# Overfull experts' operations moved between the splits of expert 0, and more unread products at waits of TensorE

## The edit

Four things change. (1) `tri` is made beside step `RANKS_AT` of expert 0's first half, `rank_over` runs after split 3 of the second half and `name_over` after split 5; before, all stood behind `xt_low(0)`. (2) In the drain of the cross-attention VectorE does its column maximum or its sums ahead of `weigh` in the slots that have one. (3) TensorE's first query product waits for one half of the transposed input at a time. (4) `keep_running`, a product that nobody reads, takes a count: 2 ahead of tile 0 and 1 ahead of tile 3 of expert 0, 2 in the last chain, and 1 at a new place, step 5 of chain 2.

```diff
--- before.py
+++ after.py
@@ -1373,13 +1373,14 @@
                                          in1=x_sb[:, m, :], op0=ALU.mult, op1=ALU.add).then_inc(yc_ok, 1)
 
             for k in range(NSLOT, SPREAD):
-                if NSLOT < k < DRAIN:
+                late = k == NSLOT or k % SJ in (V_MR, V_U)
+                if k < DRAIN and not late:
                     weigh(0, k + 1, k + 1)
                 for m in chains_in(k, 1):
                     chain(m, k - CHAIN_AT[m])
                 if k < DRAIN:
                     slot(0, k, k)
-                if k == NSLOT:
+                if k < DRAIN and late:
                     weigh(0, k + 1, k + 1)
                 for m in chains_in(k, 0):
                     chain(m, k - CHAIN_AT[m])
@@ -1416,6 +1417,9 @@
                     choose(ROUTES_AT[n])
                 for m in SHARES_AT.get(n, ()):
                     shares(m)
+                if n == RANKS_AT:
+                    dve.wait_ge(mats_ok, 2)
+                    dve.tensor_scalar(tri[:], trio[:], 0.0, None, ALU.is_gt).then_inc(over_ok, 1)
                 if n == RANKS_AT + 1:
                     routes(0, MT - 1, "a")
             chain(MT - 1, 15)
@@ -1432,9 +1436,7 @@
                 over_done(dve.scalar_tensor_tensor(out=overe[:], in0=scp[:, MT - 1, NE:2 * NE], scalar=float(TK), in1=eidx[:],
                                                    op0=ALU.is_gt, op1=ALU.mult))
             def rank_over():
-                dve.wait_ge(mats_ok, 2)
-                over_done(dve.tensor_scalar(tri[:], trio[:], 0.0, None, ALU.is_gt))
-                after_over("tri")
+                after_over("overe")
                 over_done(dve.scalar_tensor_tensor(out=counted[:], in0=overe[:].unsqueeze(1).broadcast_to((P, NE, NE)),
                                                    scalar=0.0, in1=tri[:], op0=ALU.is_gt, op1=ALU.mult))
                 after_over("counted")
@@ -1453,6 +1455,10 @@
                 split_h(1, f)
                 if f == 1:
                     find_over()
+                elif f == 3:
+                    rank_over()
+                elif f == 5:
+                    name_over()
 
             def take_gates():
                 dve.wait_ge(gates_pe, 1)
@@ -1546,8 +1552,6 @@
                                   ALU.subtract).then_inc(y_lo_ok, 1)
 
             xt_low(0)
-            rank_over()
-            name_over()
             for z in range(NZ):
                 for f in range(FT):
                     split_z(z, f)
@@ -1606,7 +1610,7 @@
                     pe.wait_ge(pro_ql, t - GT + 1)
                 for dt in range(DT):
                     if t == 0:
-                        pe.wait_ge(pro_trc, DT)
+                        pe.wait_ge(pro_trc, dt + 1)
                     ins = pe.matmul(q_bank(t), wq_sb[:, dt, t * P:(t + 1) * P], xnT[:, dt, :],
                                     start=dt == 0, stop=dt == DT - 1)
                 ins.then_inc(pro_q, 1)
@@ -1771,7 +1775,7 @@
                     done(ins)
                 elif o == 2:
                     if m == MT - 1:
-                        keep_running()
+                        keep_running(2)
                     after_dve("ln1")
                     for dt in range(DT):
                         ins = pe.transpose(bank[:, dt * P:(dt + 1) * P], ln_out_of[r][:, dt * P:(dt + 1) * P], ident[:])
@@ -1786,6 +1790,8 @@
                                             lnT_of[r][:, dt, :], start=dt == 0, stop=dt == DT - 1)
                     done(ins)
                 elif o in (4, 5):
+                    if m == 2 and o == 5:
+                        keep_running(1)
                     after_dve("ksub" if o == 4 else "qsub")
                     for dt in range(DT):
                         ins = pe.matmul(bank, lnT_of[r][:, dt, :], lw_sb[:, 0 if o == 4 else 2, dt, :],
@@ -1844,9 +1850,10 @@
                         ins = pe.matmul(bank[:, 0:NE], lnT_of[r][:, dt, :], wr_sb[:, dt, :],
                                         start=dt == 0, stop=dt == DT - 1)
                     done(ins)
-            def keep_running():
-
-                pe.matmul(scp[:, MT - 2, :], ident[:], lw_sb[:, 0, 0, :], start=True, stop=True)
+            def keep_running(n):
+
+                for _ in range(n):
+                    pe.matmul(scp[:, MT - 2, :], ident[:], lw_sb[:, 0, 0, :], start=True, stop=True)
 
             def h_tile(p, f):
 
@@ -1909,8 +1916,10 @@
                 for m in chains_in(k, 0):
                     chain(m, k - CHAIN_AT[m])
                 for f in BESIDE.get(k, ()):
-                    if f in (0, 3):
-                        keep_running()
+                    if f == 0:
+                        keep_running(2)
+                    elif f == 3:
+                        keep_running(1)
                     h_tile(0, f)
             for n in range(N_BESIDE, 2 * FT):
                 if n < FT:
@@ -2059,7 +2068,7 @@
                 "x2 stats2 aggr2 eps2 ln2 lnT_lo logit top diff index topf oh0 oh1 cnt 1+e w0 w1 gw0 sel gw tw2")
 ROUTE_NO = number("pos_a both_a sum_a slot_a pos_b both_b sum_b slot_b")
 PAIR_NO = number("others step moved_w move kept place0 place1 weight0 weight1 index")
-OVER_NO = number("overe tri counted overi pick0 pick1 pick2 unitf unit")
+OVER_NO = number("tri overe counted overi pick0 pick1 pick2 unitf unit")
 
 
 # ---- launch ----
```

## What the kernel has to compute

```python
def reference(x, ctx, ...):
    x = x + xattn(layernorm(x), ctx)      # 16 heads of 64; softmax(q k^T) v, times tanh(gate)
    x = x + linear_attn(layernorm(x))     # 8 heads of 64; softmax over features of q, over tokens of k
    x = x + moe(layernorm(x))             # below
    return x

def moe(x):
    logits = x @ W_router + b_router
    top_vals, top_idx = top_k(logits, 2)
    weights = softmax of the two, zero elsewhere
    for e in range(8):                    # D_FF = 1024
        h = relu(x @ W1[e] + b1[e])
        y = h @ W2[e] + b2[e]
        out = out + y * weights[:, e] where e was chosen
```

## Baseline

| what | before |
|---|---|
| median of 3 runs | 929.99 us (921.87 to 930.99) |
| profiled execution: its own time, its span | 927.24 us, 925.5 us |
| PE busy | 894.2 us (97%) |
| PEld busy | 782.7 us (85%) |
| DVE busy | 685.6 us (74%) |
| ACT busy | 542.8 us (59%) |
| POOL busy | 594.2 us (64%) |
| granted clock of PE, mean | 0.996 |

### Its profile

One profiled execution on the slowest core, in us unless ns is written; L12 is line 12 of the kernel. 1 busy time (PEld: TensorE's weight loads), 2 busy tenths in 40 slices (PEclk: granted clock), 3 DMA queues, 4 the chain that ended last, 5 costly groups with the idle time before them and its releaser, 6 DMA issues. The chain is left out here.

```text
span 925.5 us, 17222 instructions
## 1 busy us (share of the span) xinstructions
PE 894.2 (97%) x6258; PEld 782.7 (85%) x6258; DVE 685.6 (74%) x1170; ACT 542.8 (59%) x979; POOL 594.2 (64%) x647
## 2 busy tenths in 40 slices
PE   8999999999999999999999999999889998799998
PEld 5568989898898988989898898988778677698997
DVE  6659787877978787797787879676666676867666
ACT  3647666576665766666575665657463442466663
POOL 5649578947957886795796689471000507587775
PEclk9999999999999999999999999999999999899999
DMA  5962223312322331232222122110201422366642
GB/s 166 337 222 70 60 79 81 94 52 79 92 60 80 90 89 51 78 94 63 79 76 61 47 55 67 47 38 1 69 1 62 133 80 69 107 223 228 211 143 80
DMA packets 102803, 88.24 MB, mean 95 GB/s; under 512 B 10032, under 2 KB 98112, under 8 KB 102720
## 3 DMA queue, kind: packets, MB, share of 16 engines
q1 hardware_dynamic: 101952, 85.04, 30.7%
q0 software_dynamic: 768, 2.10, 0.7%
HBM read 67.46 MB, written 19.66 MB: 94 GB/s over the span
## 5 line engine op out<-in xcount | busy, mean ns | idle before, releaser
L1676 PE MATMUL scp<-cn,pt_hi 128*128 128x258 f32 (+1 forms) x832 | 238.9, 287 | 1.5 <-ACT u_sb L900 1.5
L1677 PE MATMUL scp<-cn,pt_hi 128*128 128x256 f32 (+1 forms) x832 | 234.9, 282 | 0.0
L1678 PE MATMUL scp<-cn,pt_lo 128*128 128x258 f32 (+1 forms) x832 | 234.8, 282 | 0.0
L884 ACT ACTIVATE st<-sps 128x512 f32<-128x512 f32 (+1 forms) x208 | 123.6, 594 | 160.1 <-PE sps L1658 160.1
L1166 DVE TENSOR_TENSOR pt_lo<-st,pt_hi 128x512 fp32r<-128x512 f32 (+1 forms) x208 | 199.4, 959 | 14.9 <-ACT pt_hi L893 14.3
L1141 DVE TENSOR_TENSOR st<-st,mbc 128x512 f32<-128x512 f32 (+1 forms) x208 | 161.9, 779 | 40.0 <-ACT mbc L914 39.4
L1658 PE MATMUL sps<-qk_hi,ct_hi 128*128 128x512 f32 (+1 forms) x416 | 168.0, 404 | 3.5 <-DVE cmax L1152 2.6
L1676 PEld LDWEIGHTS scp<-cn,pt_hi 128*128 128x128 f32 (+1 forms) x832 | 156.9, 189 | 10.4 <-DVE pt_lo L1166 2.6
L1658 PE MATMUL sps<-qk_hi,ct_lo 128*128 128x512 f32 (+1 forms) x416 | 164.2, 395 | 0.0
L1677 PEld LDWEIGHTS scp<-cn,pt_hi 128*128 128x128 f32 (+1 forms) x832 | 157.2, 189 | 7.5 <-issue 0.2
L744 POOL TENSOR_TENSOR cn<-raw,zero 128x256 fp32r<-128x256 f32 (+1 forms) x104 | 83.7, 805 | 124.3 <-PE scp L1678 116.0
(11 more groups left out here) (305 smaller groups left out, 1481.6 us busy)
## 6 DMA issues: line engine op xcount, KB each, us to landing
w_raw<-W SPq DMA_DIRECT2D x22, 1024.0 KB, 7.6
raw<-ctx_t SPq DMA_DIRECT2D x96, 128.0 KB, 2.2
raw<-ctx_n SPq DMA_DIRECT2D x96, 128.0 KB, 2.1
raw<-qk_scratch SPq DMA_DIRECT2D x56, 128.0 KB, 2.0
xg_scratch<-zrow SPq DMA_DIRECT2D x32, 128.0 KB, 2.3
yg_scratch<-zrow SPq DMA_DIRECT2D x32, 128.0 KB, 2.3
qk_scratch<-stage_b SPq DMA_DIRECT2D x4, 896.0 KB, 6.3
qk_scratch<-stage_a SPq DMA_DIRECT2D x4, 896.0 KB, 6.8
```

The source lines that it names most:

```text
L884: act.activation(st[0:rows(j), par, j, :], sps[0:rows(j), u % 2, :], ACT.Copy).then_inc(out_ok, 1)
L1676: pe.matmul(scp[:, t, 0:D + 2], hi, cn[0:rows(j), j, 0:D + 2], start=j == 0, stop=False)
L1677: pe.matmul(scp[:, t, 0:D], hi, cn[0:rows(j), j, D + 2:CNW], start=False, stop=False)
L1678: ins = pe.matmul(scp[:, t, 0:D + 2], lo, cn[0:rows(j), j, 0:D + 2], start=False, stop=j == SJ - 1)
```

## On the chip

Run time went down by 0.84%.

The changed kernel took 921.34 us (median of 17 runs, 918.66 to 922.17) where the kernel before took 930.02 us (17 runs, 921.87 to 931.23). The ratio is 0.9916 with a 95% interval of 0.9902 to 0.993, which is 6.5 to 9.1 us of 930. The profiled execution took 922.14 us with a span of 920.4 us, 5.1 us under the span profiled before. So the two profiles show less than the 17 runs do, and the rest has to be looked for in other executions.

The account below looks back on a forecast made before the run. TensorE was taken as held by VectorE ahead of unit 0, the units behind as bound by TensorE. Savings of 5.6, 2 and 0.5 us less 1 us gave some 7 us, perhaps 1 us more by the clock: 922 us, range 914 to 931.

Parts of the forecast that it names:

- the drain and the start: Cross-attention drain and first query product: earlier column maximum and sums save about 2 us of waits, the query product about 0.5 us.
- the move of the overfull experts' operations: Ahead of unit 0: moving tri, counted and the picks saves 5.6 us, from 6.9 + 1.5 - 0.8 - 2.
- GpSimd holds the operations: Before unit 0's first split: tri (3.40 us) and counted (5.25 us) are held up by GpSimd's gapless run through SBUF.
- The costs named: Picks at about 782.4 us, ahead of the last two splits: 0.8 us of work and about 2 us of holding by GpSimd.
- the 1.5 us of low clock behind the old wait: Fifteen products from 796.64 to 800 us stand 0.21 us apart and not 0.12, about 1.5 us more, counted as saved.
- The unread products: Added products cost about 1 us where they outlast their waits; perhaps 1 us saved where they keep up a falling clock.

## Afterwards

### Why the prediction came out

The forecast was 922 us, from a sum of about 7 us saved and perhaps 1 us more through the clock; the kernel took 921.34 us, 7.8 us by the ratio. The total was right, and in part by luck: the drain and the start were priced some 3 us too low, the move of the overfull experts' operations some 1.6 us too high, and the two errors cancel. Which of the two gave more is not settled; alone, each took the kernel to a median of nearly the same time (923.84 and 923.71 us).

**The cause.** TensorE waits less for VectorE at two places, and loses less time at the lower clock behind such waits. The two parts of the change were measured alone on one chip, where the kernel before took 928.25 us. The new order of VectorE's work in the drain, with the earlier first query product, gave 5.5 us (ratio 0.9941, interval 0.9919 to 0.9963; 4.4 us between the medians). The move of the overfull experts' operations gave 4.0 us (0.9957, 0.9941 to 0.9974; 4.5 us between the medians). The intervals overlap, 3.4 to 7.5 us and 2.4 to 5.5 us. Both together, with the unread products left as they were, gave 7.9 us (0.9915, 0.9885 to 0.9945). The waits that shrank are TensorE's 6.9 us in unit 0 (to 0.4 us) and its 1.8 and 1.5 us in the drain (to 0.6 and 0.3 us); the lower clock is 1.2 and not 2.4 GHz (granted clock 0.50 to 0.51).

**GpSimd holds the operations: right.** The prediction took `tri` and `counted`, two of the overfull experts' operations (3.40 and 5.25 us for 64 elements), as held up by GpSimd's run through SBUF, and expected them to pass quickly in their new places; they took 0.18 and 0.46 us. With GpSimd paused and nothing else changed they took 0.18 and 0.22 us, TensorE's wait of 6.9 us shrank to 0.4 us, and the kernel was 6.3 us faster (0.9932, 0.9908 to 0.9956). The Trainium skill, "SBUF — State Buffer", section "Who interferes with whom", says that a VectorE instruction with two SBUF inputs contends with a GpSimd instruction that reads SBUF. The trace agrees: `counted` and the picks read two tensors of SBUF and take 0.22 and 0.32 us beside an idle GpSimd, up to 5.25 and 4.50 us beside a busy one. `tri`, with one such input, took 0.18 us beside an idle GpSimd and 3.40 us beside a busy one.

**The move was worth 5.6 us: too high.** It measured 4.0 us alone, and 2.9 us between the two profiles. The costs named were there: the picks went from 0.32 to 1.55 us, and the naming took 2.15 us ahead of the last two splits, against 2.8 us reckoned (0.8 of work, 2 of holding). The step that failed is what came behind them. The sum gave back the 1.5 us of low clock behind the old wait and charged nothing for a new one. But TensorE's wait ahead of unit 0's transposes grew from 1.0 to 3.1 us, and behind it the clock fell to 0.51 in the profile: the transposes and twelve products up to unit 0 took 4.73 us where they had taken 2.57 us. The low clock moved with the wait and did not go. The kernel with the move alone shows it as well (3.6 us, then 0.66), and so does the changed kernel with the old number of unread products (3.0 us, then 0.78). With the naming put behind the last split no wait stood ahead of the transposes, and from the last chain to the last unit it was 2.9 us less in the profile, though a stretch of low clock (0.90 and 0.76) then stood some 5 us earlier, behind another wait of 2.2 us; that kernel's time, 918.23 us with a ratio of 0.9894 (0.9847 to 0.9941), does not separate it from the changed kernel.

**The drain and the start were worth 2 + 0.5 us: too low.** They measured 5.5 us (3.4 to 7.5). The waits behaved as read: 1.8 to 0.6 us, 1.5 to 0.3 us, and the first query product 0.5 us earlier. In the profiles TensorE was 3.3 us earlier behind the second of these waits (670.14 against 673.46 us). What the sum left out, as far as the profiles tell, is the clock again. The kernel before was profiled once with 1.00 in all windows of the drain; in a second profile it had 0.81 and 0.84 from 660 to 670 us, and that passage took 13.93 us and not 12.41 us. The same profile had 0.66 from 10 to 15 us, behind the wait of 1.7 us for the first query product, and its first eight products took 5.37 us and not 3.67 us; the change makes that wait 1.0 us. Of the four profiles taken with the old order two had the low clock in the drain, and one of these at the start too. Of 22 of its runs 17 had a mean clock of 0.993 or 0.994, while none of the ten with the new order alone fell under 0.996, and none of the four profiled kernels with that order has a window under 1.00 ahead of 775 us. One profile is one execution, and the first one did not show the usual case. That this clock makes up the whole difference between 3.3 and 5.5 us is argued and not shown: two of the ten runs, at 918.0 us, carry over 1 us of it.

**The unread products cost 1 us and may save 1 us: half seen.** From the drain's second wait to the last chain it is 93.76 us with the added ones and 92.58 us without, so they cost 1.2 us there. That they save anything by the clock wasn't seen, and without the added ones the ratio is 0.9915 against 0.9916, so that their net effect is open within about 3 us.

**What stays open.** Why GpSimd lets `tri` through after 0.56 us in one execution and after 3.40 us in another of the same program isn't explained, and so it is open how often the 6.9 us wait comes at all. The two parts alone add up to 9.5 us where both together gave 7.9 us; the intervals, 1.5 to 3 us each way, don't tell whether they share something. Which of the drain's order and the first query product keeps the clock up where wasn't tried.

### What to carry to other kernels

An operation of VectorE that takes ten times what its shape should is worth a look at GpSimd's timeline in the same microseconds: move it to where GpSimd is idle, or give GpSimd a pause, before it is called slow. Here the pause alone gave 6.3 us and the move alone 4.0 us, with intervals that overlap. A small operation put ahead of the last one that TensorE waits for costs its own length and can cost time at the lower clock behind the wait, 2.2 us here; behind that one it cost neither in the profile, and the times left the gain open. And where the times of one program spread by 8 us, compare the mean clock of all its runs, or profile it twice, before a term is sized from one trace.

### What the runs showed of the hardware

- The hold of one VectorE operation by GpSimd's unbroken run changes between executions of one program: `tri` 3.40 us and 0.56 us, `counted` 5.25 us and 0.69 us. It isn't bounded by one GpSimd operation: the eight of 5.59 us are 0.7 us each.
- A wait of TensorE of 3.1 us ahead of the transposes was followed by some 5 us at a granted clock of 0.51 in the profile after. Behind a wait of 1.0 us at the same place the kernel before kept 1.00.
- Low clock also came in some executions without a long wait: 0.66 (660 to 665 us) among waits of 1.8 us and less, and 0.66 (10 to 15 us) behind a wait of 1.7 us, which in another execution of the same program had 1.00 behind it.
